# First-layer queries and keys of a two-layer decoder: stacks by way of DRAM in place of stacks by transposes

## The diff under test

Layer 0 no longer makes stacks by transposes. The rotated queries and keys of a sequence are turned to feature-major by f32 transposes (`turn`, three units of two, two and one chunks of 128 features, the first chunk being the keys), split in three there by ScalarE and VectorE (`turn`, `turnlow`), stored to DRAM by unit and part (`store0`), and loaded into the stacks (`load0`). The first sequence's stores and loads are issued ahead of the loads of x, wo0, wf0 and the rest, and the second's after wq1, with the loads of a half held until the half before has its probabilities. The two sequences' keys have different places in `kstack`. Layer 1 loads its stacks by 16 heads in place of 8. The order of the woven steps is changed (`AFTER`), `scales` and the `ctxq` steps come later. Lines that only take the old path away are partly left out.

```diff
+        "first": [9, 12],
+        "start": [12, 14, 15, 16, 17, 20],
+        "ahead0": [0, 1, 3, 5, 6, 6, 9, 10, 11, 13, 14, 15],
...
+UNITS = ((0, 2), (2, 4), (4, 5))
+
+def kslot(L, b, h):
...
-    s = weave([("proj", 0, 0), ("proj", 0, 1), ("rope", 0, 0), ("rope", 0, 1), ("proj", 0, 2)] + split(0, 0) + split(0, 1)
-              + [("rope", 0, 2)] + split(0, 2) + [("proj", 0, 3), ("rope", 0, 3)] + split(0, 3),
-              stack(0, 0) + stack(0, 1) + stack(1, 0) + peak(0, 0) + stack(1, 1) + peak(0, 1) + peak(0, 2) + peak(0, 3)
-              + ready(0), AFTER["start"])
-    attend = weave(work(0) + work(1) + flush(),
-                   peaks(1) + stack(2, 0) + ready(1) + stack(2, 1) + peaks(2) + stack(3, 0) + ready(2) + stack(3, 1),
-                   AFTER["ahead0"])
+    def turned(b):
+        return [("turn", b, 0), ("turnlow", b, 0), ("turn", b, 1), ("turnlow", b, 1), ("turn", b, 2), ("turnlow", b, 2)]
+    first = weave([("proj", 0, 0), ("proj", 0, 1), ("rope", 0, 0), ("rope", 0, 1)] + turned(0)
+                  + [("rope", 0, 2), ("rope", 0, 3)] + turned(1), [("proj", 0, 2), ("proj", 0, 3)], AFTER["first"])
+    s = weave(first, peaks(0) + ready(0), AFTER["start"])
+    attend = weave(work(0) + work(1) + flush(), peaks(1) + ready(1) + peaks(2) + ready(2), AFTER["ahead0"])
     s += weave(attend, [("ctxq", b, c) for b in range(B) for c in range(DC)], AFTER["ctxq"])
...
-        qtok = att[:, 32 * KB:44 * KB].bitcast(BF16).rearrange("p (t h s d) -> p t h s d", t=TB, h=H, s=PARTS)
-        ktok = att[:, 44 * KB:56 * KB].bitcast(BF16).rearrange("p (t h s d) -> p t h s d", t=TB, h=H, s=PARTS)
+        feats0 = att[:, 32 * KB:47 * KB].bitcast(BF16).rearrange("p (b s c t) -> p b s c t", b=B, s=3, c=DC + 1)
...
-            return tmp[:, t % 2 * n:(t % 2 + 1) * n]
+            return tmp[:, t * n:(t + 1) * n]
...
-        feats_out = nc.dram_tensor("feats", [B, DC, 3, P, 2, SEQ], BF16).ap()
+        feats0_out = nc.dram_tensor("feats0", [B, 3, DC + 1, P, SEQ], BF16).ap()
+        feats_out = nc.dram_tensor("feats", [B, 2, 3, DC, P, SEQ], BF16).ap()
...
+            def store0(b, j, part):
+                lo, hi = UNITS[j]
+                sp.wait_ge((turn_high, turn_mid, turn_low)[part], b * len(UNITS) + j + 1)
+                sp.dma_start(feats0_out[b, part, lo:hi, :, :].rearrange("c p t -> p c t"),
+                             feats0[:, b, part, lo:hi, :]).then_inc(stored0[part][j], 16)
+            def load0(b, lo, hi, part):
+                for j, (first, end) in enumerate(UNITS):
+                    if first < hi and lo < end:
+                        sp.wait_ge(stored0[part][j], 16 * (b + 1))
+                src = feats0_out[b, part, lo:hi, :, :].rearrange("c (h d) t -> d (c h) t", d=HD)
+                k0 = kslot(0, b, 0)
+                for s in slots[part][lo == 0]:
+                    rows = slice(s * HD, (s + 1) * HD)
+                    dst = qstack[rows, (lo - 1) * 8:(hi - 1) * 8, :] if lo else kstack[rows, k0:k0 + KV0, :]
+                    sp.dma_start(dst, src).then_inc(stacked0[b][lo], 16)
+            def stacks0_first():
+                store0(0, 0, 0)
+                store0(0, 0, 1)
+                load0(0, 0, 1, 0)
+                store0(0, 0, 2)
+                load0(0, 1, 2, 0)
+                load0(0, 0, 1, 1)
+                load0(0, 1, 2, 1)
+                store0(0, 1, 0)
+                load0(0, 0, 1, 2)
+                load0(0, 1, 2, 2)
+                store0(0, 1, 1)
+                store0(0, 2, 0)
+                store0(0, 1, 2)
+                store0(0, 2, 1)
+                store0(0, 2, 2)
+                for part in range(3):
+                    load0(0, 2, 3, part)
+                for part in range(3):
+                    load0(0, 3, 5, part)
+            def stacks0_second():
+                for j in range(len(UNITS)):
+                    for part in range(3):
+                        store0(1, j, part)
+                for part in range(3):
+                    load0(1, 0, 1, part)
+                filled(sp, ("probs", 0, 0, NGH - 1))
+                for part in range(3):
+                    load0(1, 1, 3, part)
+                filled(sp, ("probs", 0, 0, NG - 1))
+                for part in range(3):
+                    load0(1, 3, 5, part)
             def store(b, c, part):
                 sp.wait_ge((qk_high, qk_mid, qk_low)[part], b * DC + c + 1)
-                sp.dma_start(feats_out[b, c, part], feats[:, b, part, c, :, :]).then_inc(feats_stored[part], 16)
-            def load(b, c, part):
-                sp.wait_ge(feats_stored[part], 16 * (b * DC + c + 1))
+                sp.dma_start(feats_out[b, :, part, c, :, :].rearrange("w p t -> p w t"),
+                             feats[:, b, part, c, :, :]).then_inc(feats_stored[part][c % 2], 16)
+            def load(b, half, part):
+                for c in range(2):
+                    sp.wait_ge(feats_stored[part][c], 16 * (b * 2 + half + 1))
                 if part == 0:
-                    filled(sp, ("probs", b, 1 - b, 2 * c + 1))
+                    filled(sp, ("probs", b, 1 - b, half * NGH + NGH - 1))
+                heads = slice(half * HALF, (half + 1) * HALF)
                 for which, stack in enumerate((qstack, kstack)):
-                    src = feats_out[b, c, part, :, which, :].rearrange("(h d) t -> d h t", d=HD)
+                    src = feats_out[b, which, part, 2 * half:2 * half + 2, :, :].rearrange("c (h d) t -> d (c h) t", d=HD)
                     for s in slots[part][which]:
-                        sp.dma_start(stack[s * HD:(s + 1) * HD, c * 8:(c + 1) * 8, :], src).then_inc(stacked[c], 16)
+                        sp.dma_start(stack[s * HD:(s + 1) * HD, heads, :], src).then_inc(stacked[half], 16)
             def stacks(b):
-                for c in range(DC):
-                    store(b, c, 0)
-                    if c:
-                        load(b, c - 1, 2)
-                    store(b, c, 1)
-                    load(b, c, 0)
-                    store(b, c, 2)
-                    load(b, c, 1)
-                load(b, DC - 1, 2)
+                for half in range(2):
+                    store(b, 2 * half, 0)
+                    if half:
+                        load(b, 0, 2)
+                    store(b, 2 * half, 1)
+                    store(b, 2 * half, 2)
+                    for part in range(3):
+                        store(b, 2 * half + 1, part)
+                        if part:
+                            load(b, half, part - 1)
+                load(b, 1, 2)
...
             w(ctxn, io["ctx"].rearrange("b (c p) n -> p b c n", p=P), "ctxn")
+            stacks0_first()
             w(x[:, :, :], io["x"].rearrange("(t p) n -> p t n", p=P), "x")
             w(wo0, chunks("wo0"), "wo0")
             w(wf0, chunks("wf0"), "wf0")
...
             w(wq1, chunks("wq1"), "wq1")
+            stacks0_second()
             sp.wait_ge(ctx_quant, B * DC)
             w(wk1, chunks("wk1"), "wk1")
...
-                elif k == "stack":
-                    _, L, b, half, tl = st
-                    name = st + ("q", 0)
-                    ps = filled(dve, name)
-                    h0 = half * HALF
-                    release(V.tensor_copy(qstack[0:STK, h0:h0 + 8, tl * P:(tl + 1) * P],
-                                          ps[0:STK].bitcast(BF16).rearrange("p (h t) -> p h t", h=8)), name)
+                elif k == "turn":
+                    _, b, j = st
+                    n = b * len(UNITS) + j
+                    lo, hi = UNITS[j]
+                    if n >= 2:
+                        dve.wait_ge(turn_low, n - 1)
+                    ps = filled(dve, st)
+                    dve.wait_ge(turn_high, n + 1)
+                    release(V.tensor_tensor(rest0[:, n % 2, 0:hi - lo, :],
+                                            ps[:, 0:(hi - lo) * SEQ].rearrange("p (c t) -> p c t", t=SEQ),
+                                            feats0[:, b, 0, lo:hi, :], ALU.subtract), st)
+                elif k == "turnlow":
+                    _, b, j = st
+                    n = b * len(UNITS) + j
+                    lo, hi = UNITS[j]
+                    dve.wait_ge(turn_mid, n + 1)
+                    V.tensor_tensor(feats0[:, b, 2, lo:hi, :], rest0[:, n % 2, 0:hi - lo, :], feats0[:, b, 1, lo:hi, :],
+                                    ALU.subtract).then_inc(turn_low, 1)
+                    if b == 0 and j == len(UNITS) - 1:
+                        scales()
...
-                    if k == "rope":
-                        released(act, ("proj", L, t))
-                        if t >= TB:
-                            for nm in stack_names(0, 0, 1):
-                                filled(act, nm)
-                        parts(qtok[:, tl, :, 0:3, :], q, H, 3).then_inc(part1_ready, 1)
-                        A.activation(ktok[:, tl, 0:KV0, 0, :], kk, ACT.Copy)
```

(139 more changed lines are left out.)

## The computation

```python
# layer 0 self-attention: x is (2, 256, 512), 32 heads of 16, 8 key heads
qkv = jnp.einsum('bsd,od->bso', x, w_qkv)
q, k, v = ...                        # q (2, 32, 256, 16), k and v (2, 8, 256, 16)
q = _apply_rope(q, cos, sin)         # halves x1, x2: [x1*cos - x2*sin, x2*cos + x1*sin]
k = _apply_rope(k, cos, sin)
k = jnp.repeat(k, N_REP, axis=1)     # 4 query heads share a key head
v = jnp.repeat(v, N_REP, axis=1)
scores = jnp.einsum('bhqd,bhkd->bhqk', q, k) * scale
scores = jnp.where(causal, scores, jnp.finfo(scores.dtype).min)
out = jnp.einsum('bhqk,bhkd->bhqd', jax.nn.softmax(scores, axis=-1), v)
return jnp.einsum('bso,do->bsd', out.transpose(0, 2, 1, 3).reshape(batch, seq_len, 512), w_o)
```

## Baseline

| | |
|---|---|
| runs | 688.36, 688.23, 682.06 us; median 688.23 us |
| profiled execution | 684.1 us, its span 682.2 us, TensorE's mean granted clock 0.976 |
| TensorE (PE) busy | 620.6 us, 91% of the span |
| VectorE, ScalarE, GpSimd busy | 394.6, 311.8, 162.3 us |
| TensorE busy from 0 to 20, 20 to 51, 51 to 100 us | 12.67, 21.72, 43.52 us |
| end of the second tile's rope (L802) in the chain of waits | 19.5 us |
| first scores (L1397), first maxima of a half transposed (L1415) | 30.32, 51.20 us |
| six stack loads of layer 1 in a row: time to issue them | 2.74 us |
| loads of weights and inputs issued from 9.56 us on, up to wq1 at 42.17 us | 5.25 MB |

### One profiled run, no edit

The page is one execution under the profiler, slowest core; times in us unless marked ns, Lnnn a source line. Parts: engine busy times, 40 slices in busy tenths (PEclk is TensorE's granted clock), DMA queues, the critical chain, the costliest instruction groups (busy, mean ns, idle before and its releaser), DMA issues.

```text
span 682.2 us, 11468 instructions
## 1 busy us (share of the span) xinstructions
PE 620.6 (91%) x4452; PEld 478.6 (70%) x4452; DVE 394.6 (58%) x764; ACT 311.8 (46%) x613; POOL 162.3 (24%) x130
## 2 busy tenths in 40 slices
PE   7669889799969889997999998999999999999995
PEld 3548666558547577675698986888788777879862
DVE  1685446742577435653601288656867878778624
ACT  1646442443213333035433376656666655657620
POOL 1008620031000220000100002444444433445411
PEclk9988899899989999999999999899999999999999
DMA  7810012002540404582004301000000000000000
GB/s 271 287 62 2 2 36 89 1 1 62 152 128 19 108 25 133 161 236 52 0 1 112 74 1 61 2 0 1 1 1 1 2 1 31 1 2 1 1 1 31
DMA packets 48084, 36.73 MB, mean 54 GB/s; under 512 B 21408, under 2 KB 38560, under 8 KB 48032
## 3 DMA queue, kind: packets, MB, share of 16 engines
q1 hardware_dynamic: 48032, 36.01, 17.9%
HBM read 31.80 MB, written 4.19 MB: 53 GB/s over the span
## 4 chain that ended last, share of the span: by engine, by line
PE 74%; DVE 12%; ACT 8%; issue 4%; POOL 1%; DMA 0%; POOLq 0%; ACTq 0%; SPq 0%; DVEq 0%
PE psum L1319 15%; PE psum L1602 5%; PE psum L1569 4%; PE psum L1325 4%; PE psum L1327 4%; PE psum L1326 4%; PE psum L1339 3%; PE psum L1397 3%; PE psum L1404 3%; PE psum L1587 3%; PE psum L1428 3%; PE psum L1588 2%; PE psum L1558 2%; PE psum L1589 2%; PE psum L1559 2%
## 5 line engine op out<-in xcount | busy, mean ns | idle before, releaser
L713 POOL TENSOR_TENSOR att<-att,xrden 128x768 f32<-128x768 f32 x64 | 94.0, 1468 | 190.9 <-DVE xrden L1022 190.9
L1139 ACT ACTIVATE att<-psum 128x1536 f32<-128x1536 f32 x32 | 46.4, 1451 | 81.0 <-PE psum L1408 81.0
L1014 DVE TENSOR_REDUCE xnb<-psum 128x1 f32<-128x768 f32 x64 | 61.1, 954 | 24.8 <-PE psum L1560 24.7
L726 POOL TENSOR_TENSOR stats<-stats,powers 128x1 f32<-128x1 f32 x24 | 16.3, 679 | 224.7 <-DVE stats L745 224.7
L1404 PE MATMUL psum<-att 96*128 96x256 bf16 (+1 forms) x256 | 59.3, 249 | 4.6 <-ACT att L1139 3.6
L1280 ACT ACTIVATE att<-psum,xnb 128x768 f32<-128x768 f32 x64 | 57.9, 904 | 11.7 <-DVE xnb L1014 11.6
L1406 PE MATMUL psum<-npartT,tables 96*128 96x256 bf16 (+1 forms) x256 | 57.3, 246 | 0.0
L1569 PE MATMUL psum<-identf,att 128*128 128x128 f32 x384 | 53.3, 275 | 3.7 <-DVE wxqlow_b L1031 3.6
L1397 PE MATMUL psum<-att 96*128 96x128 bf16 (+1 forms) x256 | 43.4, 259 | 8.3 <-DVE nmax L863 8.1
L1408 PE MATMUL psum<-tables 128*128 128x128 bf16 x256 | 50.7, 221 | 0.0
L1290 ACT ACTIVATE end<-psum 128x512 fp32r<-128x512 f32 x64 | 27.9, 488 | 45.3 <-PE psum L1569 45.0
(11 more groups left out here) (216 smaller groups left out, 1516.7 us busy)
## 6 DMA issues: line engine op xcount, KB each, us to landing
att<-feats SPq DMA_DIRECT2D x96, 64.0 KB, 2.4
feats<-att SPq DMA_DIRECT2D x24, 128.0 KB, 2.1
wts<-in_wxq SPq DMA_DIRECT2D x16, 144.0 KB, 2.6
wts<-in_wxo SPq DMA_DIRECT2D x4, 576.0 KB, 8.0
wts<-in_ctx SPq DMA_DIRECT2D x1, 2048.0 KB, 10.0
wts<-in_wo SPq DMA_DIRECT2D x2, 1024.0 KB, 9.8
wts<-in_wf SPq DMA_DIRECT2D x2, 1024.0 KB, 9.9
wts<-in_ctxT SPq DMA_DIRECT2D x1, 2048.0 KB, 9.1
```

Source lines behind the costliest of these rows:

```text
L713: nc.gpsimd.tensor_tensor(v, v, xrden[:, u % 4:u % 4 + 1].to_broadcast([P, KEYS]), ALU.mult).then_inc(xnorm_ready, 1)
L1014: V.tensor_reduce(xnb[:, u % 4:u % 4 + 1], ps[:, 0:KEYS], AX.X, ALU.max, negate=True).then_inc(xnb_ready, 1)
```

## On the chip

The kernel now needs 1.4% more time.

The changed kernel took 695.89 us (median of four runs, 694.7 to 698.75) against 687.69 us for the kernel before, measured beside it: a ratio of 1.014, 95% interval 1.0087 to 1.0194. It is slower, by about 8 us. The profiled execution took 698.75 us with a span of 696.9 us, where the one before had 684.1 and 682.2. The first is the slowest of its four runs and the second faster than its median, so the two traces lie 14.7 us apart where the medians lie 8.2 apart.

A forecast was written before the change was run, and what follows sets the result against it. TensorE's order of work and the exchanges it waits for were taken as the bound; 9 us removed less 2 lost, layer 1 about nothing, gave 7 off the profiled 684.1, about 677; stated as 679 us, range 667 to 690.

The forecast's parts named there:

- the last term of the sum: Layer 1: no TensorE wait on stack loads was listed, so halving their number gives about nothing.
- The first layer's term: Layer 0, first 100 us: 2 us lost up to 51.20 us, 9 us removed after it, so 7 us off.
- the 9 us: Layer 0 after 51.20 us: four stacks' transposes, evictions and gaps, about 2.3 us each, leave the chain.
- The start: Up to 51.20 us: first scores wait for store, twelve loads and a landing, until 32 or 33 us; 2 us lost.
- A price without weight in the sum: Layer 0: the 20 added f32 transposes of 128x128 cost 0.281 us each, 5.6 us.
- should land about when needed; for this I take off nothing: Layer 0, second sequence (batch 1): loads wait for a half's last probs, yet land about when needed; nothing taken off.
- The way to the slower side that the prediction named: Batch-1 stores and loads queue behind 5 MB of weights; TensorE waits some 8 us per batch; about 697 us; slower: 0.12.

## Review

### Why the prediction was wrong

The forecast was 679 us, 7 us off by the first layer and nothing from the second; the kernel took 695.89 us, against 687.69 before.

The step that failed is the last term of the sum: that halving the number of loads in layer 1 "gives about nothing", because the list of waits before showed no wait of TensorE for stack loads there. That absence was read as slack. Before, the scores of 8 heads waited for the loads of these 8 only. In the second sequence the other 8 were not there yet: the first scores of layer 1 began at 267.44 us, and the last loads of the second 8 heads were issued at 271.70 us and after, while TensorE worked on the first 8. (In the first sequence there was some slack: those loads were issued by 178.3 us, and the first scores began at 183.09.) TensorE's and SyncE's timelines of the kernel before:

```profile
267.44 0.22 PE L1397 MATMUL psum<-att 96*128 96x128 bf16 x1
271.70 0.92 SPq L590 DMA_DIRECT2D att<-feats  x2
```

The change makes the first scores of a half wait for all 16 heads. **This wait for whole halves in layer 1 is the main cause of the slowdown.** Going back to 8 heads in layer 1 alone took the changed kernel from 695.89 to 680.17 us; putting only layer 1's part into the kernel before took that from 686.69 to 696.94 us; and with loads by 8 heads kept, letting TensorE wait for 16 heads cost 11.6 us of the 15.7 by itself. In the changed kernel TensorE stands for 6.7 and 6.1 us ahead of layer 1's first scores of the two sequences, and then works at 0.57 of its clock from 185 to 190 us. The Trainium skill, "TensorE: Matmul & The Clock Gate", Part 1, has the clock depend on how busy the engine has been of late; the trace agrees, with 0.50 granted in the 6 us behind a stand of 3.7 us.

The 4 us left of the 15.7 go with the rest of layer 1's edit: the first 8 heads' loads are held until the second 8 are stored, and the transfers are larger. Issuing each as two changed the time by 1.9 us, within the intervals, so the runs do not part the two. Nor need the costs add. In the changed kernel the last store of the second 8 heads (7.6 and 7.0 us to land) stands on the chain just ahead of the loads that end both stands, so holding the loads may keep TensorE waiting without the wait for 16 too; a kernel with the loads held and the scores awaited by 8 heads was not run. The same part of the change cost 10.3 us in the kernel before and 15.7 in the changed one: in the former TensorE came to the first sequence's layer-1 scores 7.3 us later, and waited 0.5 us there in place of 6.7.

The first layer's term, 9 us saved less 2 lost, came out near its size by the medians: with layer 1 put back, the rest of the change took 680.17 us against 686.69, 6.5 us. That is luck, for the traces do not show it where the forecast put it. From the first transposed maxima (51.20 us before, 52.31 changed) to the first sequence's heads the kernel before took 45.9 us and the changed one 44.5, so little of the 9 us is seen there. The heads in the chain of waits, before and changed:

```profile
97.13 0.64 PE psum L1440 x4
96.79 0.64 PE psum L1461 x4
```

Another 3.4 us came between the last transposed maxima of layer 0 and the second sequence's heads, 53.7 us before (126.45 to 180.18) and 50.3 changed (126.21 to 176.52), where the forecast had no term; what in the change gives them was not run. The start can't be judged to 2 us. The first scores were expected when the stacks land at 32 or 33 us, and began at 32.87; the first maxima came 1.1 us later than before, where 2 us were expected. But with only layer 1's part put into the kernel before, so with the same lines up to there, they came at 54.54 us, 3.3 us later than in the trace of before. A price without weight in the sum was off as well: the 20 new transposes were put at 0.281 us each, 5.6 us, from a row whose 16 transposes overlap and are 2.3 us of work together; they took 3.2 us.

What kept the 9 us from showing is the step "should land about when needed; for this I take off nothing". TensorE stood for 3.74 us before the second sequence's first scores and worked on at half clock for 6 us. With the first layer's loads by 8 heads as well, each awaited alone, the stretch from the first transposed maxima to the first heads took 38.6 us, 7.3 less than before, and the kernel 673.52 us; with only the wait for 16 put back it was 44.5 and 679.44 us. So this wait costs 5.9 us, and the 9 us for the stacks were near what their going saves once it is away.

The way to the slower side that the prediction named, second-sequence transfers queued behind the weights, gave nearly the measured time (697 us) for a reason that did not hold as told: the stand of the first layer is gone when the same loads, behind the same weights, are awaited by 8 heads, and most of the loss lay in layer 1, where none was looked for. That the two times are close is luck too.

### What to carry to other kernels

A list of waits that names no load tells that the load is hidden at its present grain, not that a larger one will be. Before you make transfers larger, ask what the consumer waits for first: where a piece is used while the next lands, the first wait grows to the last piece of the larger unit. Price such a wait of TensorE above its length, since the work behind it may run at the lower clock: here two waits of 5.9 us together cost 11.6.

### What the runs showed of the hardware

A load of 128 KB into 16 partitions (16 heads, each row of a head 512 bytes) took 6.0 us to land, one of 64 KB (8 heads) 2.4 us, so the larger ones moved bytes more slowly. From 170 to 180 us the changed kernel's DMA engines were busy for a share of 1.21, as the profile counts it, at 127 GB/s:

```profile
170.00:180.00 10.00, 7.97 (x59) 4.27 (x57) 5.57 (x15) 1.99 (x4) 0.00 (x0) 1.00 1.21 127
```

With the same bytes in two transfers each, from the same places, they were busy for 0.54 at 151 GB/s, and a store issued between such loads landed in 2.0 us, not 4.1:

```profile
170.00:180.00 10.00, 7.43 (x57) 3.78 (x55) 6.11 (x15) 1.99 (x4) 0.00 (x0) 1.00 0.54 151
```

Landing times include the time behind other transfers, and why the larger form is slower was not tried. The Trainium skill, "DMA: Bandwidth & Descriptors", Rules for kernel authors, says to join many small transfers into one large, as under 64 KB most of the time is overhead. For these loads of 64 and 128 KB the traces show the opposite, and the measurement decides: the smaller ones kept the DMA engines busy for less, and the kernel was not slower with them (693.95 us against 695.89).
